# Gated graph layers on one core: where finished states are turned, split and joined

**Profiler page.** One profiled execution on the slowest core, in us unless ns is written; L12 is line 12 of the kernel. 1 busy time (PEld: TensorE's weight loads), 2 busy tenths in 40 slices (PEclk: granted clock), 3 DMA queues, 4 the chain that ended last, 5 costly groups with the idle time before them and its releaser, 6 DMA issues.

```text
span 384.8 us, 6869 instructions
## 1 busy us (share of the span) xinstructions
PE 361.6 (94%) x2159; PEld 184.1 (48%) x2159; DVE 321.0 (83%) x641; ACT 290.3 (75%) x495; POOL 251.6 (65%) x273
## 2 busy tenths in 40 slices
PE   2999999999999999999999999999999999999950
PEld 1444555555555555444455555555555555555520
DVE  7988779989889888888898788778788888787786
ACT  3677777768888688888897777888887677767753
POOL 1895655456675587667667556788866555588773
PEclk9999999999999999999999999999999999999985
DMA  8758654345554865676533223443342333325314
GB/s 243 165 94 187 129 111 111 82 111 124 133 128 109 142 141 127 146 141 129 111 66 73 55 55 56 84 109 83 83 83 56 57 72 64 58 55 123 94 30 138
DMA packets 123476, 40.00 MB, mean 104 GB/s; under 512 B 89904, under 2 KB 123312, under 8 KB 123440
## 3 DMA queue, kind: packets, MB, share of 16 engines
q1 hardware_dynamic: 122912, 39.31, 49.1%
q10 hardware_dynamic: 528, 0.26, 0.2%
HBM read 13.34 MB, written 4.19 MB: 46 GB/s over the span
## 4 chain that ended last, share of the span: by engine, by line
PE 75%; DVE 11%; issue 5%; ACT 3%; POOL 3%; DMA 1%; SPq 0%; DVEq 0%; ACTq 0%; POOLq 0%
PE P_r L367 8%; PE P_r L369 7%; PE P_r L368 7%; PE P_z L369 7%; PE P_z L368 7%; PE P_z L367 7%; PE P_agg L384 4%; PE P_agg L382 4%; PE P_hn L367 4%; PE P_in L367 4%; PE P_in L369 4%; PE P_in L368 4%; PE P_hn L368 4%; PE P_hn L369 4%; DVE t_sb L668 2%
## 5 line engine op out<-in xcount | busy, mean ns | idle before, releaser
L948 POOL TENSOR_TENSOR e_sb<-z_sb,hT 128x512 f32<-128x512 f32 x80 | 101.7, 1271 | 100.1 <-ACT z_sb L518 99.9
L956 POOL TENSOR_TENSOR h_parts<-hT,h_parts 128x512 f16<-128x512 f32 x79 | 91.4, 1157 | 22.4 <-ACT h_parts L548 21.3
L518 ACT ACTIVATE z_sb<-P_z,bias_rz,scale 128x512 f32<-128x512 f32 x80 | 62.2, 777 | 53.5 <-PE P_z L369 53.3
L668 DVE SCALAR_TENSOR_TENSOR t_sb<-P_hn,scale,r_sb 128x512 f32<-128x512 f32 x80 | 60.0, 750 | 42.6 <-ACT r_sb L527 42.4
L532 ACT ACTIVATE P_in<-P_in,columns_sb,scale 128x512 f32<-128x512 f32 x80 | 59.8, 748 | 13.7 <-DVE P_in L674 13.2
L527 ACT ACTIVATE r_sb<-P_r,bias_rz,scale 128x512 f32<-128x512 f32 x80 | 62.3, 778 | 8.5 <-PE P_r L369 5.9
L653 DVE SCALAR_TENSOR_TENSOR P_in<-z_sb,P_in 128x512 f32<-128x512 f32 x80 | 55.5, 693 | 13.5 <-ACT P_in L532 13.2
L660 DVE SCALAR_TENSOR_TENSOR hT<-P_in,scale,e_sb 128x512 f32<-128x512 f32 x80 | 59.3, 741 | 0.3 <-POOL e_sb L948 0.3
L674 DVE TENSOR_TENSOR P_in<-P_in,t_sb 128x512 f32<-128x512 f32 x80 | 55.3, 692 | 0.4
L679 DVE TENSOR_TENSOR g_lo<-P_agg,g_hi 128x512 f16<-128x512 f32 x80 | 54.4, 681 | 0.0
L539 ACT CAST g_hi<-P_agg 128x512 f16<-128x512 f32 x80 | 46.3, 579 | 1.7 <-PE P_agg L384 1.7
(11 more groups left out here) (130 smaller groups left out, 707.4 us busy)
## 6 DMA issues: line engine op xcount, KB each, us to landing
adj_sb<-in_adj SPq DMA_DIRECT2D x16, 256.0 KB, 3.1
nodes<-in_x SPq DMA_DIRECT2D x16, 256.0 KB, 3.2
out_h<-nodes SPq DMA_DIRECT2D x15, 256.0 KB, 2.5
hT<-in_xT SPq DMA_DIRECT2D x12, 256.0 KB, 3.2
h_nodes<-h_parts SPq DMA_TRANSPOSE x79, 3.1
raw<-in_xT SPq DMA_DIRECT2D x4, 256.0 KB, 5.4
w_sb<-in_w_T SPq DMA_DIRECT2D x1, 384.0 KB, 3.4
wT_sb<-in_weightT SPq DMA_DIRECT2D x1, 320.0 KB, 4.7
```

The lines of the kernel that those rows point to most:

```text
L518: nc.scalar.activation(z_sb[step % 2][:, :], P_z[:, :], ACT.Sigmoid, bias=column(bias_rz, 1), scale=scale_col(step, OUT)).then_inc(s_zsig, 1)
L668: nc.vector.scalar_tensor_tensor(out=t_sb[step % 2][:, :], in0=P_hn[:, :], scalar=scale_col(step, BHN), in1=r_sb[step % 2][:, :], op0=ALU. ...
L948: nc.gpsimd.tensor_tensor(e_sb[step % 2][:, :], z_sb[step % 2][:, :], hT[TILE[step]][:, :], ALU.mult).then_inc(s_e, 1)
L956: nc.gpsimd.tensor_tensor(lo(h_parts[buf(step)]), hT[TILE[step]][:, :], hi(h_parts[buf(step)]), ALU.subtract).then_inc(s_hlo, 1)
```

**Old kernel.**

| quantity | value |
|---|---|
| time, median of 3 runs | 387.59 us (386.98 to 388.26) |
| the profiled execution: time, span | 386.61 us, 384.8 us |
| TensorE matmul busy | 361.6 us, 94% |
| VectorE busy | 321.0 us, 83% |
| ScalarE busy | 290.3 us, 75% |
| GpSimd busy | 251.6 us, 65% |
| chain that ended last | PE 75%, DVE 11%, issue 5%, ACT 3%, POOL 3%, DMA 1% |
| mean granted TensorE clock | 0.984 of full speed |

**Computes.**

```python
A = (adj != 0).astype(x.dtype)
h = x
for l in range(5):
    m = jnp.einsum('bnd,de->bne', h, weight[l])
    agg = jnp.einsum('bij,bid->bjd', A, m)
    h = _gru_cell(agg, h, w_ih, w_hh, b_ih, b_hh)   # r, z sigmoid; n tanh; h = (1-z)*n + z*h
return _layernorm(x + h * mask[..., None])           # over the channels, eps 1e-5
```

**Modification.** Splits and joins of the lower halves on VectorE move from behind g_lo to in front of t. Ranks 5, 6 and 7 are turned by the DMA transpose instead of by TensorE, in slots 51, 54 and 57. For every rank turned by transfer, ScalarE unscales in slots 4 and 5 after the split instead of 3 and 4 after it. The scaled starts of tiles 11 to 15 move from slots 29 to 41 to slots 42 to 46. The batch of ranks 5 to 10 in the normalization becomes two, 5 to 7 and 8 to 10; the second chain runs three stages a slot in slots 71 to 74, and the later normalizations begin in slot 71 instead of 72, with one fewer in each of slots 77, 78 and 79.

```diff
-    START = {16: 5, 17: 6, 19: 7, 21: 8, 22: 9, 23: 10, 29: 11, 32: 12, 35: 13, 38: 14, 41: 15}
+    START = {16: 5, 17: 6, 19: 7, 21: 8, 22: 9, 23: 10, 42: 11, 43: 12, 44: 13, 45: 14, 46: 15}
@@
-    SPLIT_UP = {24: 0, 27: 1, 30: 2, 33: 3, 36: 4}
-    BY_TRANSFER = 5
-    TURN = {51: 5, 53: 6, 55: 7, 57: 8, 59: 9, 61: 10}
+    SPLIT_UP = {24: 0, 27: 1, 30: 2, 33: 3, 36: 4, 51: 5, 54: 6, 57: 7}
+    BY_TRANSFER = 8
+    TURN = {62: 8, 64: 9, 66: 10}
     TURN_EARLY = {77: 11, 78: 12, 79: 13}
-    UNSCALE = {27: (0, (0, 1)), 28: (0, (2, 3)), 30: (1, (0, 1)), 31: (1, (2, 3)), 33: (2, (0, 1)), 34: (2, (2, 3)),
-               36: (3, (0, 1)), 37: (3, (2, 3)), 39: (4, (0, 1)), 40: (4, (2, 3))}
-    for _rank, _slot in ((5, 52), (6, 54), (7, 56), (8, 58), (9, 60), (10, 62)):
-        UNSCALE[_slot] = (_rank, (0, 1, 2, 3))
+    UNSCALE = {63: (8, (0, 1, 2, 3)), 65: (9, (0, 1, 2, 3)), 67: (10, (0, 1, 2, 3))}
+    for _slot, _rank in SPLIT_UP.items():
+        UNSCALE[_slot + 4] = (_rank, (0, 1))
+        UNSCALE[_slot + 5] = (_rank, (2, 3))
@@
-    RESIDUAL = {30: 0, 33: 1, 36: 2, 39: 3, 42: 4, 53: 5, 55: 6, 57: 7, 59: 8, 61: 9, 63: 10, 78: 11, 79: 12, 80: 13}
-    STATS = {31: 0, 34: 1, 37: 2, 40: 3, 43: 4, 54: 5, 56: 6, 58: 7, 60: 8, 62: 9, 64: 10}
-
-    NORM_BATCHES = [(0, 5), (5, 11), (11, 14), (14, 16)]
+    RESIDUAL = {30: 0, 33: 1, 36: 2, 39: 3, 42: 4, 57: 5, 60: 6, 63: 7, 64: 8, 66: 9, 68: 10, 78: 11, 79: 12, 80: 13}
+    STATS = {31: 0, 34: 1, 37: 2, 40: 3, 43: 4, 58: 5, 61: 6, 64: 7, 65: 8, 67: 9, 69: 10}
+    NORM_BATCHES = [(0, 5), (5, 8), (8, 11), (11, 14), (14, 16)]
@@
-    CHAIN = {44: (0, 0), 45: (0, 2), 46: (0, 4), 47: (0, 6), 48: (0, 8), 49: (0, 10),
-             65: (1, 0), 66: (1, 2), 67: (1, 4), 68: (1, 6), 69: (1, 8), 70: (1, 10)}
+    CHAIN = {44: (0, (), (0, 1), ()), 45: (0, (), (2, 3), ()), 46: (0, (), (4, 5), ()), 47: (0, (), (6, 7), ()),
+             48: (0, (), (8, 9), ()), 49: (0, (), (10, 11), ()),
+             65: (1, (), (0, 1), ()), 66: (1, (), (2, 3), ()), 67: (1, (), (4, 5), ()), 68: (1, (), (6, 7), ()),
+             69: (1, (), (8, 9), ()), 70: (1, (), (10, 11), ()),
+             71: (2, (0,), (1,), (2,)), 72: (2, (3,), (4,), (5,)), 73: (2, (6,), (7,), (8,)), 74: (2, (9,), (10,), (11,))}
@@
     _counts = {50: 3, 51: 3, 52: 3, 53: 1, 54: 3, 55: 1, 56: 3, 57: 1, 58: 2,
-               72: 3, 73: 3, 74: 3, 75: 3, 76: 3, 77: 4, 78: 3, 79: 2}
+               71: 3, 72: 3, 73: 3, 74: 3, 75: 3, 76: 3, 77: 3, 78: 2, 79: 1}
@@ VectorE's slot loop
+            def chain_part(entry, part):
+                for i in entry[part]:
+                    norm_stage(entry[0], i)
@@
                     row_stats(STATS[s], (0, 1))
+                if s in SPLIT_UP:
+                    split_down(SPLIT_UP[s])
+                if s - 2 in SPLIT_UP:
+                    join_down(SPLIT_UP[s - 2])
+                if s in CHAIN:
+                    chain_part(CHAIN[s], 1)
                 reset_hidden(s)
                 if RAMP - 1 <= s < STEPS - 1:
                     aggregate_low(s + 1)
@@
                 if s in CHAIN:
-                    batch, first = CHAIN[s]
-                    for i in (first, first + 1):
-                        norm_stage(batch, i)
-                if s in SPLIT_UP:
-                    split_down(SPLIT_UP[s])
-                if s - 2 in SPLIT_UP:
-                    join_down(SPLIT_UP[s - 2])
+                    chain_part(CHAIN[s], 2)
                 candidate(s)
                 if s >= 1:
                     new_state(s - 1)
@@
                     row_stats(STATS[s], (2, 3))
+                if s in CHAIN:
+                    chain_part(CHAIN[s], 3)
```

**Estimate beforehand.** The prediction took TensorE to bound the middle of the kernel, at 4.33 us a slot. Its terms summed as 387.59 - 1.5 - 1.3 - 0.2 = 384.6 us, with a range from 383.4 to 386.5.

**Outcome.** Change in run time: +1.0%.

The changed kernel takes 391.54 us (median, 390.79 to 392.24) against 387.31 us for the kernel before (386.98 to 388.26) in the same comparison: 1.010 of its time, 95% interval 1.0081 to 1.0119. The change made the kernel slower by about 4 us.

What follows compares the result with a forecast made beforehand.

Steps and rivals of the forecast that it cites:

- the 0.41 us copy fits there: Splits and joins go into VectorE's 0.63 us idle time ahead of t, in slots with splits and joins: -1.5 us.
- a split of 0.41 us on the loop: In eight slots from 152.52 to 188.80 us, the split between g_lo and the sum makes TensorE lose 1.64 us.
- splits, starts and unscalings on separate ScalarE slots: Spreading these ScalarE operations over separate slots was part of regaining nearly all of the 1.64 us loss: -1.5 us together.
- three turns leave TensorE: Turns of ranks 5 to 7: a slot with a turn takes 4.77 us against 4.33, so -1.3 us for three.
- the chain in slots 71 to 74: The second chain, three stages a slot, has at most one stage on the loop and costs about nothing.
- fewer late normalizations: One normalization fewer in each of slots 77 to 79, where the last state waits 0.30 us: about -0.2 us.
- The way to a slower kernel that was named: Added halves of ranks 5 to 7, with unscalings in slots 65 and 67, delay the loop: about 388.9 us; slower 0.03.

**Why the prediction was wrong.**

The measured outcome is 1.010 of the time before, some 4 us slower, where 3 us faster was forecast. The main cause: VectorE's split and join copies, put in front of t, begin just after GpSimd's product for the low part of a state begins, and are held until that product is over. They take 1.32 to 1.45 us each, in a gap of 0.6 us, where the splits took 0.41 to 0.68 us and the joins 0.45 us before. So t comes late, and TensorE, which had lost 1.64 us from slot 27 to 39, loses 5.85 us there. With these sixteen copies written as reductions over an axis of length one, in the same place, each took 0.68 to 0.73 us and the kernel took 385.39 us, 0.9933 of before. With the copies unchanged but GpSimd's product cut from 512 to 64 columns beside fifteen of the sixteen (which leaves out part of the result), these took 0.42 to 0.59 us and the kernel took 385.12 us; the one copy left beside a whole product took 1.32 us. The hold of these copies, with what follows from it, is thus worth 6.66 us in all (234.50 against 227.84 us from slot 27 to 79, the second with the reductions).

The Trainium skill, page "SBUF — State Buffer", section "Who interferes with whom", says that VectorE's second pair of SBUF ports is shared with GpSimd, that copies and `tensor_scalar` in a two-port mode take it, that whoever issues first keeps it for the whole instruction, and that `tensor_reduce` on this chip never takes it. This case agrees: copies took 1.41 us behind a product of 1.16 us, the making of A (the adjacency tile, a `tensor_scalar`) 1.51 us behind one of 1.26 us, the reduction 0.68 us beside one of 1.16 us. In which mode the copies ran no trace here shows.

Point by point:

- **That VectorE idles 0.63 us ahead of t, that the 0.41 us copy fits there, and that 1.5 us come back.** This step failed, by the duration. The gap was read rightly, and with reductions in it, which aren't held, the whole loss of 1.64 us did come back (51.98 us from slot 27 to 39 against 53.61). But 0.41 us was read behind g_lo, between GpSimd's product for the low part of a state and its `z*h`. VectorE's idle time ahead of t in slot 27, from 136.93 to 137.56 us, lies inside such a product of GpSimd's. The kernel before even has a VectorE instruction that begins 0.05 us behind one, a making of A (the adjacency tile) near the start, and it took 1.39 us instead of 0.42. Timeline of GpSimd, then of VectorE, before:

```profile
29.58 1.15 POOL L956 TENSOR_TENSOR h_parts<-hT,h_parts 128x512 f16<-128x512 f32 x1
...
136.81 1.16 POOL L956 TENSOR_TENSOR h_parts<-hT,h_parts 128x512 f16<-128x512 f32 x1 [0.28 <-ACT h_parts L548]
```

```profile
29.63 1.39 DVE L684 TENSOR_SCALAR A<-adj_sb 128x512 f16<-128x512 f32 x1
```

- **That the loss of 1.64 us comes from a split of 0.41 us on the loop, where the halves of ranks 1 to 4 are split and joined.** Read too simply. VectorE's split and join of rank 1 lie ahead of that stretch (139.18 and 148.04 us, the stretch begins at 152.52), and behind its split of 0.41 us TensorE lost nothing (17.33 us from slot 27 to 31). Where time was lost, the splits of ranks 2 and 4 took 0.66 and 0.68 us and a making of A 0.68 us, each begun while GpSimd added the residual. So a part of the loss was already such a hold; how large a part, no run separates.
- **That splits, starts and unscalings on separate ScalarE slots help.** Failed in the changed kernel. With the unscaling a slot later, z is ready earlier in slots 27 and 33, GpSimd's `z*h` starts 0.03 and 0.09 us ahead of VectorE's making of A, and A takes 1.51 and 1.46 us. The kernel before with only the copies moved, where both took 0.41 us, lost 2.03 us more than before from slot 27 to 39, and took 1.0042 of before. With the tables moved too it is 4.20 us more. This part rests on the comparison of these two kernels; no run moved the unscalings alone.
- **That three turns leave TensorE, for 1.3 us.** Right in size. With the hold gone, slots 39 to 68 take 126.93 us against 128.24 before, 1.31 us less. In the changed kernel held copies of ranks 5 to 7 ate 0.80 us of it.
- **That the chain in slots 71 to 74 costs about nothing.** Failed by a small amount: slots 68 to 79 take 48.96 us against 48.54, and about as long where the copies aren't held. The stages ahead of t are held in the same way, even on 12 columns. Timeline of VectorE, then of GpSimd, after, slots 72 and 73:

```profile
340.32 1.16 DVE L788 TENSOR_SCALAR rstd<-row_sum 128x12 int32<-128x12 int32 x1
...
344.83 1.15 DVE L799 SCALAR_TENSOR_TENSOR newton<-half 128x12 f32<-128x12 f32 x1
```

```profile
340.29 1.16 POOL L966 TENSOR_TENSOR h_parts<-hT,h_parts 128x512 f16<-128x512 f32 x1 [0.70 <-ACT h_parts L552]
...
344.81 1.15 POOL L966 TENSOR_TENSOR h_parts<-hT,h_parts 128x512 f16<-128x512 f32 x1 [0.84 <-ACT h_parts L552]
```

- **That fewer late normalizations give back 0.2 us at the end.** The wait of 0.30 us for GpSimd is gone, and the last state starts 5.73 us after TensorE's last such product, that of slot 79, instead of 5.97, so 0.24 us. What follows that start took about 13.4 us against 13.3. It took 13.9 us in the kernel before with only the copies moved, where nothing in it was changed, so the times can't show a gain of this size.
- **The way to a slower kernel that was named** (the loop of VectorE and ScalarE falling behind TensorE's slot) is what happened, but not through the added ranks or slots 65 to 67: from slot 39 to 68 the changed kernel is 0.51 us faster than before. It happened from slot 27 to 39, by the copies that were there already.

Putting the copies back behind g_lo and keeping the rest gave 388.03 us, no change against before. The 1.31 us of the turns went to the chain (0.40 us) and to a split in slot 33 that now met GpSimd's `z*h` and took 1.49 us (1.05 us more from slot 27 to 39), 0.14 us more than they gave. So behind g_lo the place is also only good by its timing.

Not tried: the chain's stages of slots 71 to 74 moved behind g_lo. That they cost the 0.4 us is read from the traces only.

**What to carry to other kernels.**

Before moving an operation into another engine's or its own idle time, ask which engines run in that gap, not only how long it is: a duration read in one place holds there alone. A VectorE copy between SBUF tiles that must stand beside a GpSimd product may be better as a slower instruction that isn't held (here 0.68 us against 0.41 alone and 1.41 held). And a helper that starts earlier can hurt: z a little sooner put GpSimd's product ahead of VectorE's operation instead of behind it.

**What the runs showed of the hardware.**

- A VectorE instruction held by GpSimd ends only after GpSimd's does, however small it is. Each of the 26 held copies of 128x512 beside a whole product, in the changed kernel and in the kernel before with only the copies moved, ended 0.28 to 0.32 us after the product. A stage on 128x12 ended 0.02 to 0.04 us after it, and so took 1.15 to 1.17 us beside a product of 1.16 us, against 0.15 to 0.17 us alone. Operations with one operand in PSUM (t, g_lo, the sum, the new state) kept their 0.67 to 0.75 us throughout.
- The hold goes by who starts first, and differences of 0.02 to 0.04 us decided it. It also goes the other way: with GpSimd's product cut to 64 columns, eight copies began that much ahead of it and took 0.42 to 0.46 us, and the product took 0.55 to 0.56 us instead of 0.31. GpSimd's join copy took 0.98 us in the changed kernel, where it starts while VectorE's held join is unfinished, against 0.76 us before.
